# Gated cross-attention: eight PSUM banks shared out otherwise between scores and maximum chunks

**Profiler page.** One profiled execution on the slowest core, in us unless ns is written; L12 is line 12 of the kernel. 1 busy time (PEld: TensorE's weight loads), 2 busy tenths in 40 slices (PEclk: granted clock), 3 DMA queues, 4 the chain that ended last, 5 costly groups with the idle time before them and its releaser, 6 DMA issues. The chain is left out here.

```text
span 1111.9 us, 16045 instructions
## 1 busy us (share of the span) xinstructions
PE 882.7 (79%) x4883; PEld 365.6 (33%) x4960; DVE 748.7 (67%) x2513; ACT 562.8 (51%) x1048; POOL 246.3 (22%) x307
## 2 busy tenths in 40 slices
PE   3232377899999699999989989999888988058797
PEld 1111133344323234333224434323223221044556
DVE  7422296786788477678876767888678840059884
ACT  1102004456667455667655566666576778004651
POOL 9200005314500044432004441400001000421000
PEclk8556598999999899999999999999899999588999
DMA  4233961321174342115615200370601000520001
GB/s 138 68 103 109 152 100 50 103 77 49 54 128 70 61 132 76 55 46 120 108 38 134 68 24 20 88 139 2 165 1 23 11 2 11 143 96 0 20 19 39
DMA packets 49533, 78.95 MB, mean 71 GB/s; under 512 B 12700, under 2 KB 38304, under 8 KB 47904
## 3 DMA queue, kind: packets, MB, share of 16 engines
q1 hardware_dynamic: 43424, 69.09, 27.0%
q0 software_dynamic: 2368, 6.43, 1.7%
q10 hardware_dynamic: 3648, 2.30, 0.8%
HBM read 58.04 MB, written 19.55 MB: 70 GB/s over the span
## 5 line engine op out<-in xcount | busy, mean ns | idle before, releaser
L672 DVE CUSTOM_DVE_ANT_0 junk<-ps,bias 128x401 bf16<-128x401 f32 (+1 forms) x1024 | 534.5, 573 | 188.9 <-PE ps L926 185.2
L637 ACT ACTIVATE probs<-ps 128x512 f32<-128x512 f32 (+1 forms) x832 | 445.0, 602 | 265.1 <-PE ps L948 200.7
L926 PE MATMUL ps<-kst,qst 112*128 112x401 bf16 (+1 forms) x1024 | 346.5, 345 | 72.4 <-DMA kst<-maskrow_d 34.4
L948 PE MATMUL ps<-qst,kst 128*128 128x512 bf16 (+1 forms) x759 | 289.6, 388 | 26.4 <-ACT probs L637 12.2
L965 PE MATMUL ps<-probs,vals 128*32 128x512 f32 (+1 forms) x1664 | 224.5, 612 | 0.1
L926 PEld LDWEIGHTS ps<-kst,qst 112*128 112x128 bf16 x1024 | 100.7, 99 | 339.5 <-DVE cmax L672 246.1
L948 PEld LDWEIGHTS ps<-qst,kst 128*128 128x128 bf16 (+1 forms) x832 | 83.1, 101 | 138.8 <-ACT probs L637 68.1
L672 DVE DVE_READ_ACCUMULATOR2_ANT cmax<- 128x1 f32 x1024 | 84.9, 83 | 0.0
L532 POOL TENSOR_SCALAR negmax<-negmax 128x16 f32<-128x16 f32 x16 | 4.5, 279 | 322.7 <-DVE negmax L680 322.6
L514 POOL TENSOR_SCALAR kp<-kf 128x512 bf16<-128x512 f32 (+1 forms) x30 | 39.6, 1322 | 138.7 <-ACT kf L612 138.7
L525 POOL DMA_DIRECT2D heads_d<-outs x16 | 10.2, 635 | 215.8 <-DVE outs L687 215.8
(11 more groups left out here) (127 smaller groups left out, 734.5 us busy)
## 6 DMA issues: line engine op xcount, KB each, us to landing
kst<-kparts_d SPq DMA_DIRECT2D x32, 400.2 KB
kparts_d<-kp SPq DMA_DIRECT2D x108, 64.0 KB
m_s<-in_mask_BxSxS_ik_dram SPq DMA_DIRECT2D x16, 401.0 KB, 4.6
kst<-kparts_d SPq DMA_DIRECT2D x32, 200.1 KB
m_s<-in_mask_BxSxS_ik_dram SPq DMA_DIRECT2D x16, 399.5 KB, 5.1
c_s<-in_ctx_dram SPq DMA_DIRECT2D x12, 512.0 KB, 4.0
qst<-qparts_d SPq DMA_DIRECT2D x96, 64.0 KB
heads_d<-outs POOLq DMA_DIRECT2D x16, 256.0 KB, 2.5
```

Of the source, the lines that this page charges most:

```text
L637: nc.scalar.activation(probs[0:r, tile % PR, h, :], ps[0:r, BANK_S + n % RING_S, :], ACT.Exp, scale=SCALE).then_inc(exps, 1)
L672: nc.vector.tensor_tensor_reduce(junk[:, n % RING_C, 0:cn], ps[:, BANK_C + n % RING_C, 0:cn], bias[:, b % 2, qt, c0:c0 + cn], 1.0, LOWEST, ...
L926: nc.tensor.matmul(ps[:, BANK_C + n % RING_C, 0:cn], qst[g][0:MAX_ROW, h, qt * P:(qt + 1) * P], kst[g][0:MAX_ROW, h, c0:c0 + cn], start=Tr ...
L948: last = nc.tensor.matmul(ps[0:r, bank, :], kst[g][:, h, kt * P:kt * P + r], qst[g][:, h, :], start=True, stop=not mixed)
```

**Timings so far.**

| what | value |
|---|---|
| median of three runs | 1110.88 us |
| profiled execution | 1113.65 us, span 1111.9 us |
| PE busy | 882.7 us (79%) |
| DVE busy | 748.7 us (67%) |
| ACT busy | 562.8 us (51%) |
| granted TensorE clock, mean | 0.910 |

**Reference program.**

```python
def attn(query, ctx, mask):                       # B 4, S 512, keys 1601, 16 heads of 16
    Q, K, V = heads(query @ Wq + bq), heads(ctx @ Wk + bk), heads(ctx @ Wv + bv)
    energy = jnp.einsum('bhqd,bhkd->bhqk', Q, K) * scale
    energy = jnp.where(m == 0, -1000000000.0, energy)
    out = jnp.einsum('bhqk,bhkd->bhqd', softmax(energy), V)
    return merge(out) @ Wo + bo
x = x + tanh(g_xattn[0]) * attn(layernorm(x), ctx_1024, mask)
x = x + tanh(g_ffn[0]) * ffn(layernorm(x))        # 256 -> 1024 -> 256, binarized weights, gelu
```

**Patch.** The ring of score banks has two banks in place of three, the ring of chunk banks four in place of three, and with it the throw-away output of the maxima (`junk`) has four buffers. The first batch's preparation goes through four banks in place of five. Two small tiles for the sums of the softmax now lie in a buffer of the mask that is no longer in use by then, which makes room for the larger `junk`.

```diff
-RING_S, RING_C = 3, 3
-BANK_S, BANK_C, BANK_J, BANK_O = 0, 3, 6, 7
-FIRST_BANKS = (6, 0, 1, 2, 7)
+RING_S, RING_C = 2, 4
+BANK_S, BANK_C, BANK_J, BANK_O = 0, 2, 6, 7
+FIRST_BANKS = (6, 0, 1, 7)
...
-        sums, recips = sb("sums2", [P, (B - 1) * H * S // P]), sb("recips2", [P, (B - 1) * H * S // P])
+        SUMS = (B - 1) * H * S // P
+        sums, recips = m_s[:, 1, :].bitcast(F32)[:, 0:SUMS], m_s[:, 1, :].bitcast(F32)[:, SUMS:2 * SUMS]
```

**Effect.** The edit cost 5.5% of the run time.

The changed kernel takes 1175.41 us (median, 1167.72 to 1176.59); the kernel before takes 1111.95 us in the same comparison: a ratio of 1.0549, 95% interval 1.0491 to 1.0606. It is slower by about 63 us. The direction was forecast; the time lies outside the range of 1119 to 1156 us.

What follows compares the result with a forecast made beforehand. TensorE's program order was taken to set the pace, with scores waiting for exponentials: about 23 us over 130 tiles, some 4 in the last group and nothing to 8 with preparation, giving 1138 us, range 1119 to 1156.

Steps and rivals of the forecast that it cites:

- the two waits of a tile: Score matmuls on two banks: third score starts 1.07 us after the first, not 0.79; fourth at 1.56, not 1.18.
- The release of a bank: After an exponential ends, freeing its score bank for the next score was put at about 0.05 us.
- the plain tile: Tile without preparation: 3.13 us, 0.18 more than now; about 23 us over 130 tiles in 10 of 16 groups.
- then 0.395 us to the value step: End of a tile on TensorE: fourth score to value step takes 0.395 us, where it now takes 0.59.
- the chunk wait that a fourth bank could give back: Chunk before the value step waits for a VectorE bank; a fourth chunk bank returns 0.2 us at most.
- the last group: Last group, with no chunks between its scores: loses more per tile, some 4 us extra.
- The groups with preparation: Six groups whose extra matmuls give exponentials time: nothing to +8 us, less a few for calmer chunks.
- The first stage: First stage, before the attention: its bank ring shrinks too, but it waits for loads; about 0.
- The other side: Exponentials release banks early, only the chunk wait counts: 0.2 us back in 130 tiles, 1085 us; faster given 0.08.

**Why the forecast was right in direction and too small.**

**Main cause.** The loss is that of the third score bank. With two score banks and only three chunk banks the kernel took 1179.29 us (ratio 1.0585); with three and three, and the rest of the change kept, 1115.66 us (ratio 1.0003, 0.9975 to 1.0032), so nothing else in the change costs time that can be measured. With two banks TensorE, whose order the plan fixes, waits for ScalarE above all at two kinds of places: in the tiles of groups without preparation for the exponentials that free the banks, and once a group, where the maxima of the next group are handed over, for ScalarE's DMA issues. With those issues moved to SyncE in both kernels about 47 us of loss are left (1150.35 against 1103.18 us); the issues add about 15.

**Right: the two waits of a tile.** It was forecast that the third score would start 1.07 us after the first and the fourth 0.49 us after that. The release of a bank, put at about 0.05 us in this, shows as 0.05: an exponential that starts at 554.22 and takes 0.60 us lets a score start at 554.87. The trace after has 1.07 (541.48 to 542.55) and 0.48 (542.55 to 543.03), with the weight loads' idle 0.57 and 0.37 us ended by exponentials. That it is these waits, and not two banks as such, shows in a run with the same two banks and the issues on SyncE, where half of the value step was put between the second and the third score: a plain tile fell from 3.23 to 3.08 us, and the time from 1150.35 to 1129.77 us. The Trainium skill, "Perfetto Trace Analysis", section "Optimization Strategy", says that the same gap repeating on the engine that should be saturated can mean too little SBUF or PSUM for the next tile; the 0.57 and 0.37 us in each plain tile agree.

**Mis-sized: the plain tile.** For a tile without preparation the forecast was 3.13 us, 0.18 more than now; the trace has 3.23, about 0.29 more. The step that failed is "then 0.395 us to the value step", from the fourth score on. It took the 0.59 us between the two before to be 0.395 plus 0.2 of waiting for a chunk bank. After, with four chunk banks and no such wait, the distance is 0.50 (543.03 to 543.53): a chunk starts 0.23 us after its score, but the value step 0.27 us after the chunk. The same 0.28 us stood before (523.28 to 523.56), so the chunk wait that a fourth bank could give back was about 0.1 us (0.31 less 0.23), not 0.2. In 99 tiles of groups without preparation, the tenth and eleventh of each left out, the loss is 25.8 us, where 0.18 us each makes 17.8; eleven tiles of the last group lost 4.7 more.

**Missed: ScalarE's DMA issues.** The forecast had no term for the place where the maxima of the next group are handed over. There ScalarE issues three DMAs in 1.81 us and takes no exponential meanwhile. With three score banks TensorE went on to the value step and idled 0.41 us; with two it idled 1.68 us ahead of it. The tenth and eleventh tile of the groups, which hold this place, are 29.9 of the 64.7 us by which the attention got longer. Two runs show what the issues are worth: with them moved to SyncE the changed kernel took 1150.35 us (ratio 1.0317 against 1.0549) and the kernel before 1103.18 (0.9899), so the stall cost about 26 us with two banks and 11 with three. The Trainium skill, "Perfetto Trace Analysis", section "DMA Instruction — HWDGE (DVE, Sync)", has the issuing sequencer free for its next instruction only at the end of the reported window; the trace agrees, with the issues from 552.36 for 1.81 us and the next exponential at 554.22. Without the stall in either kernel these tiles still differ by 12.2 us. Part of that is the plain tile's loss again; the rest is read from the trace and not shown by a run: the transposition of the maxima takes a turn in the score ring, and the score behind it waits 0.46 us for an exponential. The forecast had no term for this either.

**Nearly right: the rest.** The groups with preparation were given nothing to 8 us; away from the tenth and eleventh tiles they lost 4.3. With those tiles, and so with the term that was missing, they lost 16.2. The first stage was given about nothing, and the first value step starts at 182.2 us where it was at 183.3.

**The other side.** A fall to 1085 us, if only the chunk waits counted, did not come. With the score ring at two, three chunk banks (ratio 1.0585, 1.0546 to 1.0624) and four (1.0549, 1.0491 to 1.0606) can't be told apart, so there the chunk ring was not the limit. Four chunk banks beside three score banks were not run.

**What to carry to other kernels.**

For a ring of PSUM banks between two engines, write the start of each matmul and of each release for one whole cycle: two banks are enough only if the other work between a score and the score that reuses its bank covers score to exponential, the exponential and the release, here 1.07 us. Then look for the rare stops of the consumer, DMA issues on ScalarE's own queue among them: the third bank carried TensorE over part of such a stop, so that it cost 11 us in place of 26. Where no bank can be spared, the order of the work can stand in for part of it. Moving the whole value step round the cycle left the plain tile at 3.23 us and the kernel 15 us slower; cutting it in two and spreading the halves brought 3.08.

**What the runs showed of the hardware.**

- A chunk matmul starts 0.23 us after a score (543.03 to 543.26), a score 0.18 us after a chunk (518.41 to 518.59 in the kernel with the value step in halves), but a value step only 0.27 us after a chunk (543.26 to 543.53). A distance before an instruction of another kind isn't a wait until a kernel without the wait shows less.
- Cutting the value step's columns in half didn't halve its time: 0.57 us for 256 columns (519.47 to 520.04) against 1.0 us for 512 (543.53 to 544.71, less the 0.18 us that a score starts after its chunk).
- Three DMA issues of 1.81 us on ScalarE took 2.16 us on SyncE, and the exponentials at the traced place started without waiting for them (544.54, while the issues ran from 544.24).
